# Second diffusion step of a four-layer graph network: kept weights from one VectorE pass over a mask that ScalarE makes in two passes

## The chip, the core and the metric

The kernel runs on one core of one Trainium2 chip. The metric is the device time in microseconds of one execution; the kernel before takes 2425.99 us, the median of three runs (2425.42 to 2428.23).

The engines are named as in the profile: PE is TensorE (matmul), PEld its weight loads, DVE is VectorE, ACT is ScalarE, POOL is GpSimd, SP issues the DMAs.

## The reference

Four layers on 2048 rows of 512 features, each with a layer norm and a ReLU ahead of it and a residual sum behind it: graph attention (L0), an adaptive diffusion in two steps (L1), a propagation over the mean of the adjacency and its transpose (L2), and a graph convolution (L3). The change lies in L1:

```python
def _adj_from_feats(Xa, W1, W2, W3):
    logits = (Xa @ W1) @ W2 @ (Xa @ W3).T          # 2048 x 2048
    order = argsort(-logits, axis=1)
    vals = take_along_axis(logits, order, axis=1)
    csum = cumsum(softmax(vals, axis=1), axis=1)
    k_i = sum(csum < 0.9, axis=1) + 1              # fewest largest entries that reach 0.9
    keep = arange(n)[None, :] < k_i[:, None]
    masked = scatter(order, where(keep, vals, -inf))
    return softmax(masked, axis=1)

for s in range(2):
    A = _adj_from_feats(Xa, W1, W2, W3)
    Xf = R @ Xf                                    # R: adjacency with a diagonal, rows divided by their sums
    Xa = A @ Xa
    Z = Z + (Xf @ U1s[s] + Xa @ U2s[s])
```

So for every row the kernel has to find the cut w, the smallest of the entries that are kept, and to scale the kept ones to the sum 1. Where several entries equal the cut, only as many of them count as it takes to reach 0.9.

## The kernel before, in words

The whole network is one program of stages, one after the other: attention, dense layers, `diffuse_first`, `diffuse_second`, and a last one for L2 and L3. The change is in `diffuse_second`, from about 1290 to 1987 us of the span, and in the helper `cut_among`, which both diffusion steps call.

`diffuse_second` works in turns p = -1 to 16, a turn for each tile of 128 rows (p = 0 to 15; -1 starts things, 16 is a tail). Each engine has its own program of turns, written out by hand, and semaphores hold them together: no scheduler moves anything. VectorE's program is written out for all turns, the others loop over pairs of them. Three tiles are in flight in a turn:

- of tile p + 2, TensorE makes the logits (L1614) and VectorE finds their row maximum (`row_max`, L1422);
- of tile p + 1, ScalarE takes the exponentials e (L1570) and then VectorE and ScalarE halve in on the cut together, five times: ScalarE counts what lies above a guess by a Sign pass with an accumulator (`count_above`, L1559) and sums it by a Relu pass (`sum_above`, L1565), VectorE decides from both where the next guess lies (`decide_cut`, L1441 to L1446, four small operations; the first waits for the Sign pass, the second for the Relu pass). The next two passes wait for that decision;
- of tile p, VectorE finds the exact cut (`refine`): it keeps the 8 largest of each of 32 groups of 64 columns among the weights below an upper bound (L1460, L1465), 256 candidates in all, halves in on them five times (L1470 to L1472) and picks the cut w (`cut_among`). It then makes z, the kept weights;
- of tile p - 1, TensorE turns z by transposes (L1630), four blocks of 512 columns; ScalarE copies each block's high half out of PSUM in 16 bits (`keep_high`, L1550), VectorE makes the low half (`split_low`, L1429), TensorE multiplies by the features (L1638). ScalarE copies the product to y, scaled by the inverse of the kept sum (L1585).

Beside that, TensorE does the sparse product with the adjacency for tile p (L1675) into the bank that ScalarE has just emptied into y, and two dense products: one from x_t, the turned features (copied by ScalarE, L1589, multiplied at L1682), one from x_t2 (L1604, L1649).

The end of `refine` is what the change rewrites. From the cut w, VectorE takes one pass over all 2048 weights (L1482) that writes z = e where e >= w, and sums it to sl. `share_ties` (L886 to L898) works out from sl, from the sum above the cut and from the target how many entries equal to the cut exist (count) and how many are kept, `frac` = kept / count, and the norm. ScalarE makes `signs`, the sign of e - w, in 8 bits (L1594): 1 above the cut, 0 at it, -1 below. A second pass by VectorE makes z = max(signs, frac) * z (L1496). A flag for each row says that the search failed: a group all of whose 8 candidates lie above the cut, or a sum that does not fit. TensorE adds the flags of a tile up (the vote, L1690), VectorE reads the vote and branches (L1499 to L1506): if a row is flagged, `narrow` searches the whole tile anew by 22 trips of a loop with a pass over all weights each. At last VectorE raises `cut_done` (L1508), for which TensorE's transposes of the next turn and ScalarE's next exponentials wait.

## Time and profile before

| what | value |
|---|---|
| median of three runs | 2425.99 us |
| lowest, highest | 2425.42, 2428.23 us |
| profiled execution, its own time | 2423.52 us |
| span, first to last instruction | 2421.6 us |
| busy: PE, DVE, ACT, POOL | 2022.5, 1507.1, 1075.8, 333.2 us |
| mean granted TensorE clock | 0.934 of full speed |

The profile shows one execution. A row of an order of time has the start in us from the span's start, the duration, the engine, the line of the kernel, the operation with what it writes and reads, and in brackets how long the engine stood still before it and what released it. A small operation on VectorE is followed by the next about 0.2 us later where that one needs its result. A pass with an accumulator is followed by a short read of that accumulator.

### The profile page before, as it was taken

The numbers are of one execution on the slowest core, as the hardware profiler recorded it, in microseconds if no ns is written. First come the engines' busy times: TensorE is split into PE (matmuls) and PEld (weight loads), VectorE is DVE, ScalarE is ACT, GpSimd is POOL, SyncE is SP. The second block draws the span as 40 slices with busy tenths as digits, with TensorE's granted clock in tenths as the row PEclk, the third lists the DMA queues.
The fourth block names the chain that finished last, engine by engine and source line by source line (L and its number), as shares of the span: only waits on it lengthen the run. The fifth ranks groups of instructions, "written<-read, shape, count | busy, mean of one in ns | idle before, by whom it ended". The sixth has DMA issues, their size and how long they took to land. (4 is left out here: it accounts for less than half of the span.)

```text
span 2421.6 us, 29999 instructions
## 1 busy us (share of the span) xinstructions
PE 2022.5 (84%) x9099; PEld 901.4 (37%) x9099; DVE 1507.1 (62%) x4286; ACT 1075.8 (44%) x1261; POOL 333.2 (14%) x493
## 2 busy tenths in 40 slices
PE   3969999997655899999993778787878767999999
PEld 1542222222233444444441333333333333444444
DVE  4128999995456766666642888888888858222311
ACT  1427777773123233332324776767767715311100
POOL 0001111110621111111111010101000008000120
PEclk9979999998877999999996889898999888999999
DMA  5411011002751000000005000000000018020001
GB/s 217 143 56 42 1 35 35 1 0 88 278 211 47 21 31 30 26 30 30 29 28 196 1 20 10 20 10 20 10 20 10 18 60 297 9 91 0 0 31 39
DMA packets 58977, 135.54 MB, mean 56 GB/s; under 512 B 6696, under 2 KB 13736, under 8 KB 54760
## 3 DMA queue, kind: packets, MB, share of 16 engines
q1 hardware_dynamic: 58576, 133.80, 15.6%
q8 instruction: 36, 0.59, 0.1%
q14 instruction: 77, 0.63, 0.1%
q10 hardware_dynamic: 288, 0.52, 0.1%
HBM read 95.44 MB, written 38.86 MB: 55 GB/s over the span
## 5 line engine op out<-in xcount | busy, mean ns | idle before, releaser
L533 DVE SCALAR_TENSOR_TENSOR arena<-arena,scratch 128x1024 f32<-128x1024 f32 x256 | 312.8, 1285 | 37.8 <-ACT arena L510 37.8
L510 ACT ACTIVATE arena<-arena,scratch 128x1024 f32<-128x1024 f32 x256 | 273.1, 1138 | 94.0 <-PE banks L582 83.8
L576 PE MATMUL banks<-arena,scratch 128*64 128x512 f32 x1024 | 240.0, 608 | 33.3 <-DVE arena L533 26.5
L1559 ACT ACTIVATE scratch<-arena 128x2048 int8<-128x2048 f32 x80 | 160.0, 2000 | 71.7 <-DVE arena L1446 69.4
L1243 PE MATMUL banks<-arena 128*128 128x512 f16 x768 | 175.2, 381 | 12.5 <-DVE arena L1087 12.5
L1638 PE MATMUL banks<-arena 128*128 128x512 f16 x768 | 173.8, 379 | 0.1
L1565 ACT ACTIVATE scratch<-arena 128x2048 int8<-128x2048 f32 x80 | 160.0, 2000 | 2.1
L1675 PE MATMUL banks<-arena 128*128 128x512 f16 x512 | 115.8, 385 | 40.9 <-ACT arena L1585 40.9
L576 PEld LDWEIGHTS banks<-arena,scratch 128*64 128x64 f32 x1024 | 68.7, 138 | 201.3 <-issue 140.6
L582 PE MATMUL banks<-arena,ones 128*32 128x512 f32 x1024 | 123.1, 598 | 0.0
L1261 PE MATMUL banks<-arena 128*128 128x512 f16 x512 | 116.9, 382 | 1.6 <-ACT arena L1179 1.6
L1243 PEld LDWEIGHTS banks<-arena 128*128 128x128 f16 x768 | 74.4, 98 | 113.8 <-DVE arena L1087 19.8
L1805 PE MATMUL banks<-arena 128*128 128x512 f16 x512 | 113.0, 379 | 0.0
L1849 PE MATMUL banks<-arena 128*128 128x512 f16 x512 | 110.7, 379 | 0.0
L1638 PEld LDWEIGHTS banks<-arena 128*128 128x128 f16 x768 | 75.1, 98 | 89.2 <-issue 9.1
L498 POOL COPY scratch<-arena 128x256 f32 (+1 forms) x64 | 60.1, 940 | 324.0 <-PE banks L582 324.0
L1630 PE MATMUL banks<-eye,arena 128*128 128x128 f32 x256 | 48.9, 341 | 62.0 <-DVEq L1508 62.0
L1087 DVE SCALAR_TENSOR_TENSOR arena<-banks,arena 128x512 f16<-128x512 f32 x64 | 42.8, 689 | 91.1 <-ACT arena L1150 91.1
L1675 PEld LDWEIGHTS banks<-arena 128*128 (+1 forms) x512 | 49.6, 99 | 101.9 <-issue 38.7
L1778 PE MATMUL banks<-arena 128*128 128x512 f16 x256 | 59.6, 388 | 29.7 <-DVE arena L1989 29.7
L1413 POOL TENSOR_TENSOR arena<-arena 128x512 f32<-128x512 f32 x16 | 20.2, 1265 | 441.6 <-DVE arena L1488 417.8
L1682 PE MATMUL banks<-arena 128*128 128x512 f32 x128 | 61.2, 622 | 21.3 <-DVE arena L1488 16.8
(316 smaller groups left out, 3414.4 us busy)
## 6 DMA issues: line engine op xcount, KB each, us to landing
arena<-in_adj_t SPq DMA_DIRECT2D x16, 1024.0 KB, 4.9
arena<-in_adj SPq DMA_DIRECT2D x16, 1024.0 KB, 8.7
arena<-u_rows SPq DMA_DIRECT2D x4, 2048.0 KB, 9.7
mean_rows<-arena SPq DMA_DIRECT2D x16, 512.0 KB, 5.8
x_rows<-arena SPq DMA_DIRECT2D x32, 256.0 KB, 3.2
y_rows<-arena SPq DMA_DIRECT2D x32, 256.0 KB, 2.0
arena<-y_rows SPq DMA_DIRECT2D x32, 256.0 KB, 3.0
arena<-mean_rows SPq DMA_DIRECT2D x16, 512.0 KB, 5.7
```

The lines of the kernel that those rows point to most:

```text
L510: act.activation(weights[:, slot * 4 + q, :], u_all[r % 2][:, q, :], ACT.Exp, bias=bias).then_inc(exp_done, 1)
L533: dve.scalar_tensor_tensor(w, w, d_at(m.dst_floor, t, quad * 4 + q), m.adj_t[:, t, half * HALF:(half + 1) * HALF], ALU.max, ALU.mult).then ...
L576: pe.matmul(ps_sum[pair][64 * q:64 * q + 64, c * BANK:(c + 1) * BANK], own[:, slot, (2 * pair + q) * HD:(2 * pair + q + 1) * HD], weights[ ...
L582: last = pe.matmul(ps_den[32 * q:32 * q + 32, c * BANK:(c + 1) * BANK], m.ones[:, :], weights[:, slot * 4 + q, c * BANK:(c + 1) * BANK], s ...
L1243: last = pe.matmul(ps_x, at[:, g % 2, a, j * P:(j + 1) * P], xf[:, 4 * g + j, b, :], start=first and a == b, stop=final and a == 1)
L1261: pe.matmul(ps_x, m.adj_t[:, j, tile_rows(p)], xf[:, j, k, :], start=j == 0 and k == 0, stop=False)
L1559: act.activation(junk, e_of[nxt], ACT.Sign, bias=of(nxt, NEG_C), accum_out=of(nxt, SIGNS)).then_inc(signed, 1)
L1565: act.activation(junk, e_of[nxt], ACT.Relu, bias=of(nxt, NEG_C), accum_out=of(nxt, RELUS)).then_inc(passed, 1)
L1638: last = pe.matmul(ps_x, at[:, g % 2, a, j * P:(j + 1) * P], v[:, 4 * g + j, b, :], start=first and a == b, stop=final and a == 1)
L1675: pe.matmul(ps_x, m.adj_t[:, j, tile_rows(p)], xf[:, j, k, :], start=j == 0 and k == 0, stop=False)
L1805: last = pe.matmul(m.bank(2 + lane), m.adj_t[:, j, bass.ts(t, P)], spread[:, j, k, :], start=j == 0 and k == 0, stop=j == NT - 1 and k == 1)
L1849: last = pe.matmul(m.bank(lane), m.adj_t[:, j, bass.ts(t, P)], halves[:, j, k, :], start=j == 0 and k == 0, stop=j == NT - 1 and k == 1)
```

## The change

In `diffuse_second`, four things:

- The sum of the kept weights (now `SL`, a column of `state` beside `TARGET`) is made from the 256 candidates and the sum above the upper bound, not by a pass over all weights. z is no longer written twice.
- ScalarE makes a second mask, `marks`, from `signs`, by a Relu pass: 0 below the cut, 1 at it, 30001 above, in 16 bits. VectorE then makes z = min(marks, frac) * e in one pass, where `frac` is now count / kept, 1 or more: above the cut the weights are lifted by frac, at the cut they stand as they are, and the norm is lifted with them. A lift over 63 is flagged, and so is a group whose eighth candidate equals the cut.
- `share_ties` is written out with the two counts side by side in one operation of two columns (`pair`).
- The order changes: on VectorE the third decision (k = 2) moves from behind the cut into `cut_among`, ahead of the passes over the candidates. On ScalarE the Sign pass of the second decision moves ahead of the fourth copy of a turned block, and the copy of x_t moves behind the marks.

`narrow`, the exact search, and the first step's code stay; the first step's `q_stage` only gets another address.

```diff
@@ cut_among
     chain.link(dve.tensor_tensor(cut, cut, eighth, ALU.max))
+    if between:
+        between()
     chain.count(dve.scalar_tensor_tensor(spare, cand, cut, cand, ALU.is_lt, ALU.mult))
@@ diffuse_first
-    q_stage = m.f32(188, P, parts=64)
+    q_stage = m.f32(199.5, P, parts=64)
@@ diffuse_second
+    marks = m.f16(160, N)
...
+    pair, halfway = wide[:, 54:56], wide[:, 56:58]
@@ diffuse_second, VectorE, refine
-                          row_table[:, 10:11], s_hi)
+                          row_table[:, 10:11], s_hi, lambda: decide_cut(p, lane, 2))
                 dve.tensor_scalar(of(lane, NEG_W), w, -1.0, None, ALU.mult).then_inc(w_found, 1)
-                decide_cut(p, lane, 2)
-                wait(dve, turned, p * 4)
-                chain.link(dve.scalar_tensor_tensor(z, e, w, e, ALU.is_ge, ALU.mult, accum_out=sl))
+                chain.link(dve.scalar_tensor_tensor(junk_c, cand, w, cand, ALU.is_ge, ALU.mult, accum_out=below))
+                chain.count(dve.tensor_tensor(of(lane, SL), below, s_hi, ALU.add))
                 if exists(p, 2):
                     row_max(p + 2, lane)
...
-                chain.link(dve.tensor_scalar(over, eighths, w, None, ALU.is_gt))
+                chain.link(dve.tensor_scalar(over, eighths, w, None, ALU.is_ge))
                 chain.count(dve.scalar_tensor_tensor(over, s_above, of(lane, MOST), over, ALU.is_ge, ALU.max))
-                share_ties(dve, chain, ties, target, of(lane, INV_NORM))
-                dve.scalar_tensor_tensor(flag, sl, of(lane, LEAST), over, ALU.is_lt, ALU.max).then_inc(flagged, 1)
-                dve.wait_ge(sign_done, p + 1)
-                chain.link(dve.scalar_tensor_tensor(z, signs, frac, z, ALU.max, ALU.mult))
+                chain.link(dve.reciprocal(w_inv, w))
+                chain.link(dve.tensor_scalar(pair, state[:, lane, TARGET:SL + 1], s_above, w_inv, ALU.subtract, ALU.mult))
+                chain.link(dve.tensor_tensor(pair, pair, halfway, ALU.add))
+                chain.link(dve.tensor_scalar(pair, pair, ROUND_UP, None, ALU.add))
+                chain.link(dve.tensor_scalar(pair, pair, -ROUND_UP, 1.0, ALU.add, ALU.max))
+                chain.link(dve.tensor_tensor(kept, pair[:, 0:1], pair[:, 1:2], ALU.min))
+                chain.link(dve.reciprocal(frac, kept))
+                chain.link(dve.tensor_tensor(frac, frac, pair[:, 1:2], ALU.mult))
+                chain.count(dve.scalar_tensor_tensor(over, frac, LIFT_MOST, over, ALU.is_gt, ALU.max))
+                chain.link(dve.scalar_tensor_tensor(norm, kept, w, s_above, ALU.mult, ALU.add))
+                dve.scalar_tensor_tensor(flag, of(lane, SL), of(lane, LEAST), over, ALU.is_lt, ALU.max).then_inc(flagged, 1)
+                chain.link(dve.tensor_tensor(norm, norm, frac, ALU.mult))
+                chain.link(dve.reciprocal(of(lane, INV_NORM), norm))
+                dve.wait_ge(marked, p + 1)
+                wait(dve, turned, p * 4)
+                chain.link(dve.scalar_tensor_tensor(z, marks, frac, e, ALU.min, ALU.mult))
                 decide_cut(p, lane, 4)
@@ diffuse_second, ScalarE, turn
                 keep_high(2)
+                count_above(1)
                 keep_high(3)
-                count_above(1)
                 sum_above(1)
...
-                if exists(p, 0):
-                    act.wait_ge(x_turned, p + 1)
-                    wait(act, first_done, p)
-                    act.activation(x_t, ps_t[0], ACT.Copy).then_inc(x_t_kept, 1)
                 count_above(3)
                 sum_above(3)
                 if exists(p, 0):
                     act.wait_ge(w_found, p + 1)
                     act.activation(signs, e_of[lane], ACT.Sign, bias=of(lane, NEG_W)).then_inc(sign_done, 1)
+                    act.wait_ge(sign_done, p + 1)
+                    act.activation(marks, signs, ACT.Relu, scale=MARK, bias=m.ones[:, 0:1]).then_inc(marked, 1)
+                    act.wait_ge(x_turned, p + 1)
+                    wait(act, first_done, p)
+                    act.activation(x_t, ps_t[0], ACT.Copy).then_inc(x_t_kept, 1)
                 count_above(4)
```

In the changed kernel the lines stand 6 further down on VectorE and 19 further down on ScalarE. The pieces below are of a middle turn, by each engine's order of instructions.

ScalarE before, from the Relu pass of the first decision to the Sign pass of the fifth; L1550 is the copy of a turned block, L1559 and L1565 are a decision's Sign and Relu pass, L1585 is y, L1589 x_t, L1594 the signs:

```order
L1565 ACTIVATE scratch,arena<-arena 128x2048
L1550 ACTIVATE arena<-banks 128x512 x2
L1559 ACTIVATE scratch,arena<-arena 128x2048
L1565 ACTIVATE scratch,arena<-arena 128x2048
L1559 ACTIVATE scratch,arena<-arena 128x2048
L1565 ACTIVATE scratch,arena<-arena 128x2048
L1585 ACTIVATE arena<-banks,arena 128x512
L1589 ACTIVATE arena<-banks 128x512
L1559 ACTIVATE scratch,arena<-arena 128x2048
L1565 ACTIVATE scratch,arena<-arena 128x2048
L1594 ACTIVATE scratch<-arena 128x2048
```

ScalarE now, from the third copy of a turned block to the copy of x_t; L1569 is the copy of a turned block, L1578 and L1584 are Sign and Relu pass, L1604 y, L1609 the signs, L1611 the marks, L1614 x_t:

```order
L1569 ACTIVATE arena<-banks 128x512
L1578 ACTIVATE scratch,arena<-arena 128x2048
L1569 ACTIVATE arena<-banks 128x512
L1584 ACTIVATE scratch,arena<-arena 128x2048
L1578 ACTIVATE scratch,arena<-arena 128x2048
L1584 ACTIVATE scratch,arena<-arena 128x2048
L1604 ACTIVATE arena<-banks,arena 128x512
L1578 ACTIVATE scratch,arena<-arena 128x2048
L1584 ACTIVATE scratch,arena<-arena 128x2048
L1609 ACTIVATE scratch<-arena 128x2048
L1611 ACTIVATE arena<-scratch,ones 128x2048
L1614 ACTIVATE arena<-banks 128x512
```

The second decision's Sign pass now stands between the third and the fourth copy, a pass is added behind the signs, and the copy of x_t stands behind it.

VectorE before, around the cut; L961 ends `cut_among`, L1479 hands the cut to ScalarE, L1441 to L1446 are the third decision, L1482 is the pass over all weights, L1422 the row maximum:

```order
L961 TENSOR_TENSOR arena<-arena 128x1
L1479 TENSOR_SCALAR arena<-arena 128x1
L1441 SCALAR_TENSOR_TENSOR arena<-arena 128x1
L1443 SCALAR_TENSOR_TENSOR arena<-arena 128x1
L1445 TENSOR_SCALAR arena<-arena 128x1
L1446 SCALAR_TENSOR_TENSOR arena<-arena 128x1
L1482 SCALAR_TENSOR_TENSOR arena<-arena 128x2048
L1422 TENSOR_REDUCE arena<-banks 128x1
```

VectorE now, at the same place; L964 ends `cut_among`, L1485 hands the cut over, L1486 is the pass over the candidates, L1487 the sum `SL`, L1428 the row maximum:

```order
L964 TENSOR_TENSOR arena<-arena 128x1
L1485 TENSOR_SCALAR arena<-arena 128x1
L1486 SCALAR_TENSOR_TENSOR arena<-qk_weight,arena 128x256
L1487 TENSOR_TENSOR arena<-arena 128x1
L1428 TENSOR_REDUCE arena<-banks 128x1
L1430 TENSOR_SCALAR arena<-arena 128x1
```

The third decision is gone from here, and a pass over 256 columns stands where one over 2048 stood.

## Rows read from the trace of the kernel before

**Rows 1.** Stretches by turn: window, length, busy PE, PEld, DVE, ACT, POOL, clock, DMA.
```profile
1327.40:1362.40 35.00, 19.69 (x65) 8.63 (x65) 30.29 (x128) 25.44 (x27) 2.68 (x6) 0.70 0.00 1
1362.40:1404.50 42.10, 32.83 (x137) 15.72 (x137) 34.63 (x131) 28.97 (x32) 3.10 (x7) 0.91 0.05 15
1691.00:1732.30 41.30, 32.40 (x137) 15.58 (x137) 34.21 (x131) 28.96 (x32) 3.11 (x7) 0.91 0.05 14
...
1896.10:1935.00 38.90, 32.18 (x129) 15.69 (x129) 31.09 (x129) 28.90 (x31) 3.12 (x7) 0.86 0.04 14
```

**Rows 2.** Waits, turns 1 to 14: who waited for whom, us in total, times, longest.
```profile
DVE arena L1443 <- ACT scratch L1565: 29.8, 15, 2.0
```

**Rows 3.** VectorE's order of time in one middle turn, from L1452 to L1452.
```profile
1691.07 0.22 DVE L1452 TENSOR_SCALAR arena<-arena 128x1 f32<-128x1 f32 x1 [1.00 <-DVEq L1506]
...
1701.37 0.69 DVE L1429 SCALAR_TENSOR_TENSOR arena<-banks,arena 128x512 f16<-128x512 f32 x1 [0.88 <-ACT arena L1550]
...
1706.38 0.16 DVE L1441 SCALAR_TENSOR_TENSOR arena<-arena 128x1 f32<-128x1 f32 x1 [0.44 <-ACT scratch L1559]
1708.57 0.16 DVE L1443 SCALAR_TENSOR_TENSOR arena<-arena 128x1 f32<-128x1 f32 x1 [2.04 <-ACT scratch L1565]
...
1713.94 0.48 DVE L951 SCALAR_TENSOR_TENSOR arena<-qk_weight,arena 128x256 int8<-128x256 f32 x1
...
1717.28 2.34 DVE L1482 SCALAR_TENSOR_TENSOR arena<-arena 128x2048 f32<-128x2048 f32 x1
...
1719.66 2.29 DVE L1422 TENSOR_REDUCE arena<-banks 128x1 f32<-128x2048 f32 x1
...
1724.13 0.20 DVE L1490 TENSOR_REDUCE arena<-qk_weight 128x1 f32<-128x32 f32 x1
...
1727.60 2.35 DVE L1496 SCALAR_TENSOR_TENSOR arena<-scratch,arena 128x2048 f32<-128x2048 int8 x1
...
1730.69 0.14 DVE L1499 TENSOR_SCALAR arena<-banks 1x1 int32<-1x1 f32 x1
...
1732.30 0.21 DVE L1452 TENSOR_SCALAR arena<-arena 128x1 f32<-128x1 f32 x1 [1.34 <-DVEq L1506]
```

**Rows 4.** ScalarE's order of time in the same turn.
```profile
1703.77 0.60 ACT L1550 ACTIVATE arena<-banks 128x512 f16<-128x512 f32 x1 [2.43 <-PE banks L1630]
1704.26 1.99 ACT L1559 ACTIVATE scratch<-arena 128x2048 int8<-128x2048 f32 x1
...
1706.38 2.00 ACT L1565 ACTIVATE scratch<-arena 128x2048 int8<-128x2048 f32 x1
...
1721.53 1.99 ACT L1594 ACTIVATE scratch<-arena 128x2048 int8<-128x2048 f32 x1
```

**Rows 5.** TensorE's order of time: turn 0's L1682, heads of turns 1, 10, 15, tail.
```profile
1345.44 6.26 PE L1682 MATMUL banks<-arena 128*128 128x512 f32 x8 [4.48 <-ACT arena L1589]
...
1362.35 1.97 PE L1630 MATMUL banks<-eye,arena 128*128 128x128 f32 x8 [3.52 <-DVEq L1508]
...
1732.25 1.97 PE L1630 MATMUL banks<-eye,arena 128*128 128x128 f32 x8 [4.32 <-DVEq L1508]
1734.01 4.76 PE L1649 MATMUL banks<-arena 128*128 128x512 f32 x8
...
1934.98 1.09 PE L1630 MATMUL banks<-eye,arena 128*128 128x128 f32 x8 [1.99 <-DVEq L1508]
...
1966.41 1.10 PE L1630 MATMUL banks<-eye,arena 128*128 128x128 f32 x8 [3.10 <-DVEq L1508]
1967.34 3.60 PE L1649 MATMUL banks<-arena 128*128 128x512 f32 x8
```

**Rows 6.** Stretches of 4.5 us at two heads, columns as in rows 1.
```profile
1732.20:1736.70 4.50, 4.45 (x12) 2.96 (x13) 4.29 (x13) 4.21 (x5) 1.84 (x6) 0.54 0.01 2
1966.40:1970.90 4.50, 4.49 (x17) 2.47 (x18) 1.29 (x2) 1.09 (x2) 0.00 (x0) 1.00 0.00 0
```

**Rows 7.** Groups by line, ScalarE's pass of 512 in the last stage.
```profile
L1860 ACT ACTIVATE arena<-arena,norm 128x512 f32<-128x512 f32 x16 | 13.0, 813 | 27.3 <-DVE norm L1964 27.3
```

More of the change, by code:

```diff
@@ L132 @@
 EXP_TOP = 1025.0
+LIFT_MOST, MARK = 63.0, 30000.0
 def halving(k):
@@ L931, in narrow, with cut_among @@
     assert chain.n == NARROW_LINKS
-def cut_among(dve, chain, held, cand, spare, junk, cols, c, target, steps, last_up, base):
+def cut_among(dve, chain, held, cand, spare, junk, cols, c, target, steps, last_up, base, between=None):
     (below, up, hi, reached, cut, s_cut, w, s_above, top8, sums8, cross8, ones8) = cols
@@ L1335, in diffuse_second @@
     ties = (w, sl, s_above, w_inv, count, neg_above, kept, frac, norm)
-    (NEG_MAX, TOTAL, TARGET, LEAST, NEG_TARGET, NEG_C, NEG_TOP, INV_NORM, SIGNS, RELUS, NEG_W, MOST) = range(12)
+    (NEG_MAX, TOTAL, TARGET, SL, LEAST, NEG_TARGET, NEG_C, NEG_TOP, INV_NORM, SIGNS, RELUS, NEG_W, MOST) = range(13)
+    pair, halfway = wide[:, 54:56], wide[:, 56:58]
     LOW, HIGH, COUNT, INNER = 1.4, 4.8, 5, 5
@@ L1362, in diffuse_second @@
             sem("search"), sem("fallback"), sem("w_found"), sem("sign_done"), sem("flagged"), sem("voted"), sem("cut_done"))
+        marked = sem("marked")
         turned, at_high, at_low, product = sem("turned"), sem("at_high"), sem("at_low"), sem("product")
@@ L1519, in turn @@
                         dve.memset(gain_table[:, k:k + 1], (wide_by - narrow_by) / EXP_TOP)
+                    dve.memset(halfway[:, 0:1], 0.4999)
+                    dve.memset(halfway[:, 1:2], 0.0)
                     dve.memset(neg_start, -start_at).then_inc(ready, 1)
```

## The prediction, made before the changed kernel was run

> **What bounds the kernel now.** The change touches one stage, the second diffusion step, 16 turns of one tile of 128 rows each. I read first the busy time cut at the start of each turn (the first VectorE instruction, L1452). Turns 2 to 13 take (1896.10 - 1404.50) / 12 = 40.97 us each; turn 0 takes 35.0, turn 1 42.1, turn 14 38.9 [rows 1]. In a turn of 41.3 VectorE is busy for 34.2 us, TensorE for 32.4, ScalarE for 29.0: no engine is full, but VectorE is the nearest.
>
> Then VectorE's own order of time through one turn, for its gaps. Taking L1452 at 1691.07 as zero, it stands still three times: 0.88 us before the third split (L1429), 0.44 before the second decision (L1441), 2.04 inside that decision (L1443), besides some 1.3 at the turn's end, where the verdict is loaded and branched on [rows 3]. Over the stage ScalarE's pass L1565 kept L1443 waiting 29.8 us in 15 waits [rows 2]. All else in the turn is one VectorE instruction behind another. So a turn is VectorE's chain, 41.23 us here, of which 3.36 are waits for ScalarE.
>
> ScalarE's order shows why: the fourth copy of a turned block (L1550) starts at 1703.77, when TensorE has turned it, and the Sign and Relu passes of the second decision stand behind it, at 1704.26 and 1706.38, though the decision that they need stands ahead of L1429's wait and so was made by 1701.37 - 0.88 = 1700.5 [rows 3, 4]. The first gap is TensorE's: after 4.32 us without work its first transposes take 1.97 and the product behind them 4.76, against 1.10 and 3.60 in the tail behind turn 15 [rows 5], at a granted clock of 0.54 and 1.00 [rows 6].
>
> **The change part by part, in a middle turn.**
>
> *VectorE's passes.* The sum over all 2048 weights (L1482 to L1422, 1717.28 to 1719.66) goes: -2.38. In its place one pass over 256 candidates, as L951 with 0.48 and a short read behind it, and one addition: +0.6. The last pass stays one pass, now on a mask of 16 bits and the weights, where L1496 had a mask of 8 bits and z: both old forms take 2.34 to 2.35, so I take 2.35 for the new one. The small operations from L1490 to L1496 take 3.47 us for 16 links; the new list has one link less and fewer of the two-step kind, by the spacing of its neighbours 3.21: -0.26. Together -2.03 [rows 3].
>
> *ScalarE's second decision.* Its Sign pass now stands ahead of the fourth copy, so only the Relu pass starts behind the copy, at 1703.77 + 0.49 = 1704.26 instead of 1706.38. L1443's answer comes 2.12 us earlier, and L1441's wait is gone [rows 3, 4].
>
> *TensorE's clock.* The vote will be at about 33.0 of the turn, the next turn's first transpose at 35.9 or 35.6: a gap of 2.6 to 2.9 us. Before turn 15 the gap was 1.99, before the tail 3.10, and the transposes ran in 1.09 and 1.10; after 3.52 and 4.32 in 1.97 [rows 5]. So I take the full level (2.4 GHz) for the head of each turn. It brings the transposes and the product to their end 1.99 us sooner (6.52 against 4.53 from start to end), which removes the 0.88 before L1429; VectorE then reaches L1441 at 13.8, and L1443 at 14.1 waits only 0.1, as the copy no longer holds the Relu pass. All three waits together: 3.36 - 0.10 = -3.26 us [rows 3]; without the faster head, 2.02 us.
>
> *Turn.* 2.03 + 3.26 = 5.29 us; 40.97 becomes 35.68.
>
> *What could eat it: ScalarE.* It gains a Relu pass of 2048, int8 to 16 bits, and loses none. No row has that form. From above 3.25, four times the 0.81 us of the dearest pass of 512 (L1860) [rows 7]; from below 1.99, that of L1594, the only pass of 2048 without an accumulator [rows 4], and a cheaper one would gain nothing, since VectorE ends the turn. I take 1.99, a row of the same size. In the new order of times: third decision 19.2 to 19.9 (moved ahead of the candidates' passes, where its data have just come: a Sign pass at 14.8 and 2.12 for each of two, 19.0), Sign and Relu for the fourth until 24.3, signs 24.2 to 26.2, marks to 28.2, the x_t copy to 28.7, then count, xs, sum until 33.3. VectorE reaches the last pass at 31.2, so the mask has 3.0 us to spare; it needs the last sum at 33.8, 0.4 spare. So the Relu pass may cost 2.4 before anything moves; at 3.25 it costs 0.85 in 14 turns, 12 us. Behind the waiting pass stand the fifth decision, the verdict and with it the next turn of all engines.
>
> [...]
>
> *x_t.* Its copy moves behind the marks, to 28.7; TensorE's first product (L1682) then runs to 32.4, the transposes of xs to 32.9, the vote to 33.0. The verdict's instruction comes at 34.3, so 1.2 us cover it. In turn 0 nothing does: there L1682 already waited for x_t, and ran 6.26 at the low level [rows 5]. By the same chain (third decision, two passes, signs, marks) x_t comes some 9 us later than its 1345.4, the vote at about 1361.6, where VectorE's verdict stood at 1360.8 (the turn's end at 1362.4 less the 1.6 from L1499 to L1452) [rows 1, 3]: with its way to VectorE about 1 us lost. In turn 15 ScalarE has no decisions to make; the late x_t holds the vote back about as much as VectorE gains there.
>
> *Sum.* Turns 2 to 13: 12 x 5.29 = 63.5. Turn 1, 42.1 to 35.7: 6.4. Turn 14 has no row maximum, so ScalarE's chain ends it, at 35.2 instead of 38.9: 3.7. Turn 15 +0.5, turn 0 -1.0. In all 73.1 us. The first step's staging buffer only changes its address. The profiled execution took 2423.5 (span 2421.6), 2.5 under the median; 2423.5 - 73.1 = 2350.4, and from the median of 2426.0 it is 2352.9. I say 2353.
>
> **The rivals.**
>
> *The clock stays at 1.2 GHz at the head of the turns.* For it: turns 1 to 14 start so, one of them after only 3.52 us; the new gap is just 0.2 to 0.5 us shorter than the 3.10 that did no harm, and a pause of 1.5 us ahead of L1682 is new. Against it: both heads behind a gap of up to 3.10 ran at 1.00 [rows 5, 6]. The head then costs 1.24 us a turn more (0.88 and the 0.36 that L1443 waits again); turn 14 gains 2.4, turn 1 5.2: 12 x 4.05 + 5.2 + 2.4 + 0.5 - 1.0 = 55.7, so 2370. [...]
>
> *ScalarE becomes the bound.* Not only by its new pass: each pass starts when a decision lands, and the spare is 0.4. At the upper price of the pass 2353 + 12 = 2365. Against it: it has 12 us idle in a turn [rows 1], and its passes differ by less than 0.05.
>
> *The gain does not come.* If TensorE's vote or a wait that I missed ends the turn where it ended before, the time stays near 2426. For it, only that x_t now comes late; against it, the 1.2 us of cover.
>
> *Slower: the fallback.* The test for a full group now takes "equal" too, and a lift above 63 is flagged as well; one flagged row sends its tile through the exact search. It is 22 trips of one pass of 2.38 and three small links (0.75), then seven passes and the shares: 69 + 17 + 3 = 89 us. It decides from one flagged row in the step: 2353 + 89 = 2442. Against it: no row of that search is in the trace, and by the reference's inputs no group holds more than 6 kept of its 8 candidates and no tie is lifted by more than 20.
>
> **How the numbers follow.** Forecast 0.62, half clock 0.18, ScalarE 0.09, no gain 0.05, fallback 0.06. A measurement of this kernel can tell 0.2%, 4.9 us, from no change; the first three cases are faster by over that: 0.89, same 0.05, slower 0.06. Below 2353 lie some 15 us: 0.75 us in a turn that the fourth decision's last link may not lose, and the small links at 0.3. Above lie half clock and the dearer pass together, 55.7 - 12 = 44, so 2382. Range 2338 to 2384.
>
> **What would show it.** In the changed profile: turns of 35 to 36 us; the wait before L1443's successor down to 0.1 to 0.5 from 2.04; granted clock near 1.00 in the first 4.5 us of a turn; the new Relu pass at 1.99; VectorE's wait for marks nil. It is wrong if turns are 37 at a head clock of 0.5 (the first rival), if VectorE waits for the fifth decision's sum (the second), if VectorE waits for the vote at the verdict (the third), or if instructions of the search appear (the last).

## The result, and the profile of the changed kernel

The changed kernel takes 2358.65 us (2357.21 to 2360.73, four runs); the kernel before, run beside it, 2425.7 (2423.61 to 2428.23). The ratio is 0.9724, with a 95% interval of 0.9707 to 0.9741: 67 us less. Forecast were 2353 and a range of 2338 to 2384.

The profiled execution took 2357.68 us (span 2355.9), 1.0 under the median. The step itself, from its first VectorE instruction to the end of its loop, went from 696.4 us (1291.18 to 1987.54 in the trace before) to 626.7 (1296.02 to 1922.72 now): 69.7 less, where the prediction has 73.1. The step also begins 4.84 us later, with nothing changed ahead of it; in the traces of the ten experiments it begins anywhere from 1290.24 to 1297.13, so that part is the run's.

The busy time cut at the start of each turn, in the columns of [rows 1] (turns 2 and 3, then the first 4.5 us of each, which answer [rows 6]):

```profile
1403.23:1438.97 35.74, 30.17 (x137) 14.23 (x137) 31.93 (x131) 30.73 (x33) 3.11 (x7) 1.00 0.06 17
1438.97:1475.20 36.23, 31.67 (x137) 15.41 (x137) 32.02 (x131) 30.72 (x33) 3.11 (x7) 0.95 0.06 17
1403.10:1407.60 4.50, 4.42 (x17) 2.41 (x18) 4.26 (x13) 4.17 (x5) 1.84 (x6) 1.00 0.00 0
1438.90:1443.40 4.50, 4.47 (x13) 2.96 (x14) 4.32 (x14) 4.25 (x5) 1.84 (x6) 0.62 0.01 2
```

Turns 2 to 13 take (1834.93 - 1403.23) / 12 = 35.98 us between their first instructions, where [rows 1] gave 40.97. ScalarE's share of a turn rises from 29 to 30.7 us, VectorE's falls from 34.2 to 32. The two short stretches are the point to see: the head of a turn, TensorE's first transposes and the product behind them, ran at a granted clock of 1.00 in turn 2 and of 0.62 in turn 3, and turn 3 is 0.5 us longer.

The waits of VectorE, turns 1 to 14 (who waited for whom, us in total, times, longest), to be held against [rows 2]:

```profile
DVE arena L1449 <- ACT scratch L1584: 5.9, 15, 1.6
DVE arena L1435 <- ACT arena L1569: 3.1, 7, 0.5
```

L1449 is the old L1443, with 5.9 us where 29.8 stood; L1435 is the old L1429. One more wait stands in every turn, that of its first instruction (L1458) for the load of the verdict and the branch on it, the 1.3 us or so that the prediction counted beside the three waits; it sums to 15.9 to 16.9 in every kernel below and is left out of their sums.

VectorE through turn 2, its head at the full clock, and two instructions of turn 3, its head at the lower one (start, us, line, operation, in brackets the wait ahead); answers [rows 3]:

```profile
1417.35 0.16 DVE L1449 SCALAR_TENSOR_TENSOR arena<-arena 128x1 f32<-128x1 f32 x1 [0.16 <-ACT scratch L1584]
...
1426.06 0.48 DVE L1486 SCALAR_TENSOR_TENSOR arena<-qk_weight,arena 128x256 int8<-128x256 f32 x1
...
1426.65 2.29 DVE L1428 TENSOR_REDUCE arena<-banks 128x1 f32<-128x2048 f32 x1
...
1430.29 0.91 DVE L1452 SCALAR_TENSOR_TENSOR arena<-arena 128x1 f32<-128x1 f32 x1
1431.12 0.20 DVE L1495 TENSOR_REDUCE arena<-qk_weight 128x1 f32<-128x32 f32 x1
...
1434.28 2.35 DVE L1513 SCALAR_TENSOR_TENSOR arena<-arena 128x2048 f32<-128x2048 f16 x1
...
1448.82 0.69 DVE L1435 SCALAR_TENSOR_TENSOR arena<-banks,arena 128x512 f16<-128x512 f32 x1 [0.44 <-ACT arena L1569]
...
1453.90 0.16 DVE L1449 SCALAR_TENSOR_TENSOR arena<-arena 128x1 f32<-128x1 f32 x1 [0.45 <-ACT scratch L1584]
```

In turn 2 one wait of 0.16 is left before the turn's end, where [rows 3] had 0.88, 0.44 and 2.04. The candidate pass (L1486) is followed by the next large pass 0.59 later, the list of small operations from L1495 to the last pass takes 3.16, and the last pass on the mask of 16 bits takes 2.35. In turn 3 the waits are 0.44 and 0.45.

ScalarE in turn 2, the answer to [rows 4]:

```profile
1412.68 2.00 ACT L1578 ACTIVATE scratch<-arena 128x2048 int8<-128x2048 f32 x1 [1.31 <-DVE arena L1452]
...
1414.68 0.58 ACT L1569 ACTIVATE arena<-banks 128x512 f16<-128x512 f32 x1
1415.16 1.99 ACT L1584 ACTIVATE scratch<-arena 128x2048 int8<-128x2048 f32 x1
...
1429.29 2.00 ACT L1611 ACTIVATE arena<-scratch,ones 128x2048 f16<-128x2048 int8 x1
1431.19 0.58 ACT L1614 ACTIVATE arena<-banks 128x512 f32<-128x512 f32 x1
...
1436.12 0.19 ACT L1584 ACTIVATION_READ_ACCUMULATOR scratch<-arena 128x1 f32 x1
```

The second decision's Sign pass (L1578) has begun by the time the fourth block is turned, and only the Relu pass (L1584) stands behind the fourth copy. The marks (L1611) take 2.00, the copy of x_t (L1614) comes at 1431.19, which is 28.0 in the turn, and the fifth decision's accumulator is read by 1436.31, 0.56 before VectorE's L1449, which takes it, starts at 1436.87.

TensorE, its order of time in turns 2 and 3, the answer to [rows 5] (L1650 is the old L1630, L1669 the old L1649, L1702 the old L1682):

```profile
1403.18 1.09 PE L1650 MATMUL banks<-eye,arena 128*128 128x128 f32 x8 [2.88 <-DVEq L1525]
1404.12 3.60 PE L1669 MATMUL banks<-arena 128*128 128x512 f32 x8
...
1431.83 3.70 PE L1702 MATMUL banks<-arena 128*128 128x512 f32 x8 [1.40 <-ACT arena L1614]
...
1435.89 0.19 PE L1710 MATMUL banks<-ones,arena 128*1 128x1 f32 x2
1438.93 1.95 PE L1650 MATMUL banks<-eye,arena 128*128 128x128 f32 x8 [2.84 <-DVEq L1525]
1440.67 4.46 PE L1669 MATMUL banks<-arena 128*128 128x512 f32 x8
...
1475.16 1.09 PE L1650 MATMUL banks<-eye,arena 128*128 128x128 f32 x8 [2.52 <-DVEq L1525]
1476.09 5.30 PE L1669 MATMUL banks<-arena 128*128 128x512 f32 x8
```

The heads of turns 2 and 3 stand behind a gap of the same size, 2.88 and 2.84 us. Behind the first the transposes take 1.09 and the product 3.60, behind the second 1.95 and 4.46. The head of turn 4, the last two rows, is low in part: transposes in 1.09, but the product in 5.30. In turn 2 the product of x_t waits 1.40 and takes 3.70; the vote (L1710) stands at 1435.89, VectorE reads it at 1437.38.

### The profile page after: what moved, and what is told of

Same layout as the page of the kernel before. It is cut to its first block and busy times, and to the rows that moved or that the text cites. A ratio compares the mean times of both kernels' runs of the same rounds, so it can differ in the third digit from the quotient of the medians.

```text
span 2355.9 us, 30034 instructions
## 1 busy us (share of the span) xinstructions
PE 2001.1 (85%) x9099; PEld 888.3 (38%) x9099; DVE 1473.1 (63%) x4288; ACT 1104.8 (47%) x1277; POOL 332.9 (14%) x493
## 5 line engine op out<-in xcount | busy, mean ns | idle before, releaser
L577 PE MATMUL banks<-arena,scratch 128*64 128x512 f32 x1024 | 239.8, 607 | 33.4 <-DVE arena L534 26.7
L1578 ACT ACTIVATE scratch<-arena 128x2048 int8<-128x2048 f32 x80 | 159.9, 1999 | 32.6 <-DVE arena L1452 30.3
L1584 ACT ACTIVATE scratch<-arena 128x2048 int8<-128x2048 f32 x80 | 159.9, 1999 | 1.7
L1702 PE MATMUL banks<-arena 128*128 128x512 f32 x128 | 61.4, 624 | 33.9 <-ACT arena L1614 33.9
L1153 ACT ACTIVATE arena<-banks 128x512 f16<-128x512 f32 x64 | 36.2, 593 | 93.4 <-PE banks L1238 93.4
L696 DVE TENSOR_TENSOR arena<-arena 128x2048 f16<-128x2048 f32 x16 | 41.3, 2594 | 57.3 <-DMA mean_rows<-arena 45.3
```

Source lines behind the costliest of these rows:

```text
L577: pe.matmul(ps_sum[pair][64 * q:64 * q + 64, c * BANK:(c + 1) * BANK], own[:, slot, (2 * pair + q) * HD:(2 * pair + q + 1) * HD], weights[ ...
L1578: act.activation(junk, e_of[nxt], ACT.Sign, bias=of(nxt, NEG_C), accum_out=of(nxt, SIGNS)).then_inc(signed, 1)
L1584: act.activation(junk, e_of[nxt], ACT.Relu, bias=of(nxt, NEG_C), accum_out=of(nxt, RELUS)).then_inc(passed, 1)
```

## The experiments

Which theories an expectation sets against each other stands in it. In each experiment the sum of waits is VectorE's in turns 1 to 14 of the profiled execution, by the view of waits cut at these turns as above; the time is the median of all its runs, from which the profiled one can differ by some us. Before, it is 29.8 + 12.0 + 6.1 = 47.9 us for ScalarE's answers (L1443, L1429, L1441); in the changed kernel 9.0, which is L1449 and L1435 above. Ratios are against the kernel before, run on the same chip. The theory is the prediction's, amended by the trace after: the time is VectorE's chain of work and waits; the exchange of passes gives back its 2 us only because the moved steps bring ScalarE's answers in time, and what is missing is the head's clock. Its main rival: VectorE's shorter list brings the gain by itself, and the moves matter little.

**ScalarE's old order of copy and Sign pass.**

```diff
@@ diffuse_second, ScalarE
                 keep_high(2)
-                count_above(1)
                 keep_high(3)
+                count_above(1)
                 sum_above(1)
```

> The changed kernel (2358.65 us) with the second decision's Sign pass put back behind the fourth copy of a turned block, nothing else undone. Theory 1 (the pass behind the copy is what VectorE waited for): the decision's answer comes 1.25 us later in a turn whose head runs at the full clock and about 2.5 later in one whose head runs at half, in 14 turns: 2376 to 2394, near 2385. Theory 2 (the gain is the pass that VectorE no longer makes; ScalarE's order is worth nothing): 2359, within 3 us.

Measured: 2379.51 us, ratio 0.9802 (0.9787 to 0.9817), 20.9 above the changed kernel. The largest of VectorE's waits:

```profile
DVE arena L1449 <- ACT scratch L1584: 26.5, 15, 2.0
```

and its second decision in two turns, behind a head at the lower clock and behind a full one:

```profile
1462.66 0.16 DVE L1449 SCALAR_TENSOR_TENSOR arena<-arena 128x1 f32<-128x1 f32 x1 [2.04 <-ACT scratch L1584]
...
1499.37 0.16 DVE L1449 SCALAR_TENSOR_TENSOR arena<-arena 128x1 f32<-128x1 f32 x1 [1.43 <-ACT scratch L1584]
```

With L1435 (3.9) and L1447 (3.5) the waits are 33.9, which is 24.9 more than the 9.0. Turns 1 to 14 of this profiled execution, which took 2386.72, are 25.8 us longer (529.0 against 503.3); by the medians it is 20.9. The 2.04 of the second decision is back behind a low head, 1.43 behind a full one, and the shorter passes of VectorE don't buy it off. A chain that is bound by VectorE's own work would have kept its gain.

**The third decision back behind the cut on VectorE.**

```diff
@@ diffuse_second, VectorE
-                          row_table[:, 10:11], s_hi, lambda: decide_cut(p, lane, 2))
+                          row_table[:, 10:11], s_hi)
                 dve.tensor_scalar(of(lane, NEG_W), w, -1.0, None, ALU.mult).then_inc(w_found, 1)
+                decide_cut(p, lane, 2)
```

> The changed kernel with the third decision put back behind the cut on VectorE. VectorE does the same work. Theory 1 (ScalarE's chain from the third decision to the fifth's sum has only some 0.5 us to spare): the fourth decision's passes, signs, marks, x_t and the fifth's passes all start some 3 us later, VectorE waits 2.6 us more a turn at the fifth decision's sum, 14 turns: near 2395. Theory 2 (a moved step costs and gives nothing, as all its instructions stay): 2359, within 3 us.

Measured: 2408.26 us, ratio 0.9926 (0.991 to 0.9941): 49.6 above the changed kernel, where 2395 was expected. VectorE's waits, with L1585 for the old L1584 and L1517 the read of the vote:

```profile
DVE arena L1449 <- ACT scratch L1585: 43.1, 42, 2.4
...
DVE arena L1517 <- PE banks L1711: 15.7, 13, 2.1
```

and TensorE in one turn:

```profile
1514.49 5.13 PE L1703 MATMUL banks<-arena 128*128 128x512 f32 x8 [4.43 <-ACT arena L1615]
```

The direction was expected, the size not. ScalarE's answers cost VectorE 43.1 in place of 9.0, and a second wait of 15.7 is added: signs, marks and then x_t come later, TensorE stands for 4.43 us ahead of the product of x_t, and this takes 5.13 in place of 3.70, so the vote comes late as well. 43.1 + 15.7 - 9.0 = 49.8 stands against 47.2 us by which turns 1 to 14 of the profiled execution are longer and 49.6 by the medians. The larger part is the prediction's second rival, ScalarE as the bound; the 15.7 are its third, TensorE's vote, which the changed kernel avoids by the 1.2 us that were counted.

**The copy of x_t back ahead of the fourth decision.**

```diff
@@ diffuse_second, ScalarE
+                if exists(p, 0):
+                    act.wait_ge(x_turned, p + 1)
+                    wait(act, first_done, p)
+                    act.activation(x_t, ps_t[0], ACT.Copy).then_inc(x_t_kept, 1)
                 count_above(3)
                 sum_above(3)
...
                     act.activation(marks, signs, ACT.Relu, scale=MARK, bias=m.ones[:, 0:1]).then_inc(marked, 1)
-                    act.wait_ge(x_turned, p + 1)
-                    wait(act, first_done, p)
-                    act.activation(x_t, ps_t[0], ACT.Copy).then_inc(x_t_kept, 1)
```

> The changed kernel with the copy of x_t put back in front of the third Sign pass's successor, where it was before the change. Theory 1 (late x_t keeps TensorE at work until shortly before the next turn, and so its clock up in half of the turns): the gap before a turn's head grows from 2.5 to 2.9 to some 4.4 us, all heads run at half, 7 turns lose 0.73 us each and turn 0 gains 0.3: near 2363.5. Theory 2 (x_t's place is a matter of ScalarE's order alone, and there it frees 0.4 us of a chain that is not waited for): 2358 to 2359.

Measured: 2377.86 us, ratio 0.9801 (0.9788 to 0.9814), 19.2 above the changed kernel, where 5 was expected. VectorE's largest wait, and TensorE at the head of one turn (lines of TensorE one higher):

```profile
DVE arena L1435 <- ACT arena L1569: 20.5, 14, 1.8
```

```profile
1512.10 1.97 PE L1651 MATMUL banks<-eye,arena 128*128 128x128 f32 x8 [4.12 <-DVEq L1525]
1513.86 5.48 PE L1670 MATMUL banks<-arena 128*128 128x512 f32 x8
```

With L1449's 7.4 the waits grew by 20.5 + 7.4 - 9.0 = 18.9, near the 19.2. With the product of x_t done early, TensorE stands 3.8 to 4.15 us ahead of each head of turns 2 to 14 and all of these start at the lower level (1.2 GHz): 1.97 for the transposes and in this turn 5.48 for the product. The price of a half-clock head is so not one number: 1.5 us at L1435 here, where the head takes 7.24 from its start to its end, 0.4 in the changed kernel, where it takes 6.20 in turn 3.

**The exchange of passes alone.** All three moves undone: the edits of the three experiments above, together.

```diff
@@ diffuse_second: ScalarE's copy ahead of Sign, VectorE's third decision behind the cut,
@@ ScalarE's copy of x_t ahead of the fourth decision
+                keep_high(3)
                 count_above(1)
-                keep_high(3)
...
-                          row_table[:, 10:11], s_hi, lambda: decide_cut(p, lane, 2))
+                          row_table[:, 10:11], s_hi)
...
+                decide_cut(p, lane, 2)
...
-                    act.activation(x_t, ps_t[0], ACT.Copy).then_inc(x_t_kept, 1)
```

> The changed kernel with all three moves undone (second decision's Sign pass behind the fourth copy, third decision behind the cut, x_t in its old place), so that only the exchange of the passes is left: one VectorE pass for two, one ScalarE pass more. Theory 1 (the exchange alone only hands the turn's end to ScalarE): by the order of time of the kernel before, decision 26.1, passes for the fourth until 30.5, signs until 32.4, marks until 34.4, count, xs and sum until 39.0, and VectorE, which has 2.03 us less to do and would reach the fifth decision at 36.9, waits there until 39.1; the turn stays at 41: within 8 us of 2426. Theory 2 (the parts add up: 2.03 us less VectorE work in each of 14 turns whatever the order): near 2397.

Measured: 2428.29 us, ratio 1.0003 (0.9993 to 1.0012). VectorE's largest wait, and its last two instructions with a wait in one turn, ahead of the turn's end:

```profile
DVE arena L1449 <- ACT scratch L1585: 62.8, 42, 2.0
```

```profile
1522.43 0.70 DVE L1449 SCALAR_TENSOR_TENSOR arena<-arena 128x1 f32<-128x1 f32 x1 [0.69 <-ACT scratch L1585]
...
1530.90 0.16 DVE L1449 SCALAR_TENSOR_TENSOR arena<-arena 128x1 f32<-128x1 f32 x1 [1.70 <-ACT scratch L1585]
```

With L1435 (11.6) and L1447 (7.2) it is 81.6 us of waits, 33.7 more than before: 2.4 us in a turn, all that VectorE saved (turns 1 to 14: 573.5 us, before 572.6). The old waits of 0.85, 0.44 and 2.04 are still there, and the two rows of the turn are new, 0.69 at the fourth decision and 1.70 at the fifth. ScalarE shows why:

```profile
1518.10 2.00 ACT L1579 ACTIVATE scratch<-arena 128x2048 int8<-128x2048 f32 x1 [2.90 <-DVE arena L1452]
...
1528.71 1.99 ACT L1585 ACTIVATE scratch<-arena 128x2048 int8<-128x2048 f32 x1
```

ScalarE idles for 2.90 us until the late third decision comes, and then has one chain, two passes of the fourth decision, signs, marks, two of the fifth, to 1530.8. The new Relu pass lies in that chain. So the exchange takes 2 us off VectorE and puts 2 us on ScalarE, and by itself it is worth nothing.

**ScalarE's order alone, in the kernel before.**

```diff
@@ kernel before, diffuse_second, ScalarE
                 keep_high(2)
-                keep_high(3)
                 count_above(1)
+                keep_high(3)
                 sum_above(1)
```

> The kernel before (2425.7 us) with one change: the second decision's Sign pass ahead of the fourth copy. Theory 1 (the waits of VectorE there were 0.44 and 2.04 us a turn, and all but 0.4 of them go; the gap before a head stays near 4 us, so the clock there stays at half): 14 x 2.1 = 29 us less, near 2396. Theory 2 (the new order only pays with the shorter VectorE chain behind it, since ScalarE's later passes then hold the turn): less than 10 us gained, above 2415.

Measured: 2397.01 us, ratio 0.9884 (0.9868 to 0.9899), against 2396 expected. VectorE's waits, lines of the kernel before:

```profile
DVE arena L1429 <- ACT arena L1550: 11.4, 12, 1.7
DVE arena L1443 <- ACT scratch L1565: 7.5, 15, 1.3
```

11.4 + 7.5 = 18.9, against 47.9 before: 29.0 us less waiting, 29.1 us less time. L1441's 6.1 are gone and L1443's 29.8 are 7.5; L1429's stay, since the heads stay at the lower clock for the most part.

**The marks pass twice.** The second pass writes 128 x 2048 values to a place that nobody reads.

```diff
@@ diffuse_second, ScalarE
+                    act.activation(m.f16(164, N), signs, ACT.Relu, scale=MARK, bias=m.ones[:, 0:1])
                     act.activation(marks, signs, ACT.Relu, scale=MARK, bias=m.ones[:, 0:1]).then_inc(marked, 1)
```

> The changed kernel with the new Relu pass of ScalarE made twice, the first time into columns that are not read. Theory 1 (ScalarE's chain has 0.46 us to spare before VectorE waits for the fifth decision's sum, by the profile of the changed kernel): a pass of 2.0 us more costs 1.5 us a turn in 14 turns, near 2380. Theory 2 (ScalarE stands still for several us in each turn, so a pass more is hidden): 2359, within 3 us.

Measured: 2392.53 us, ratio 0.986 (0.9845 to 0.9875), 33.9 above the changed kernel; 2380 was expected. TensorE in one turn, and the waits of VectorE:

```profile
1513.37 5.16 PE L1703 MATMUL banks<-arena 128*128 128x512 f32 x8 [3.29 <-ACT arena L1615]
```

```profile
DVE arena L1449 <- ACT scratch L1584: 23.4, 27, 2.4
...
DVE arena L1516 <- PE banks L1711: 12.1, 13, 2.1
```

2.0 us more on ScalarE cost 2.1 in a turn (mean of turns 2 to 13: 38.06 against 35.98), more than the 2.0 less 0.4 of spare. The fifth decision waits 1.5 in a turn, so its spare was 0.5, and then VectorE waits for the vote, 0.5 to 0.8 in most turns and 2.1 in two: x_t comes 2 us later, TensorE stands 3.29 us and its product takes 5.16 in this turn, 6.7 in those two. The spare of 0.4 was about right; that the same delay also reaches the vote was not in the working. Turn 0 pays 2.0 as well: turn 1 starts 73.4 us into the step (1369.61 - 1296.19), in place of 71.4.

**TensorE kept busy behind the vote.** Six products that are read by nobody.

```diff
@@ diffuse_second, TensorE, behind the vote
+                    for k in range(6):
+                        pe.matmul(ps_x, m.adj_t[:, k, 0:P], xf[:, k, 0, :], start=True, stop=True)
```

> The changed kernel with six more 128x128x512 products of 16 bits on TensorE behind each vote (1.3 us at full clock), written to the bank that is empty then and never read; the output is the same. Theory 1 (the 5.7 us by which the forecast of 2353 was missed are mostly heads at half clock, 7 of 14): the gap before a head falls to about 1.4 us, all heads run at the full clock, 7 x 0.73 = 5 us less: near 2353.5. Theory 2 (the miss lies elsewhere, the heads cost nothing that counts): 2358 to 2360.

Measured: 2351.65 us, ratio 0.9689 (0.9676 to 0.9702), 7.0 below the changed kernel although TensorE does more. The same head as in turn 3 above:

```profile
1438.75 1.09 PE L1650 MATMUL banks<-eye,arena 128*128 128x128 f32 x8 [1.44 <-DVEq L1525]
```

The gap is 1.44 in place of 2.84, and all heads of turns 1 to 14 run their transposes in 1.09 or 1.10. VectorE's waits are 3.8 us, all at L1449, and the turns 2 to 13 take 35.56 us on average, none of them with a low head. The clock of the heads was what the forecast lacked: nothing else was touched.

**The y sum ahead of the row maximum.** VectorE's addition into y, on which GpSimd's pass waits, stands first.

```diff
@@ diffuse_second, VectorE
-                if exists(p, 2):
-                    row_max(p + 2, lane)
                 if exists(p, -1):
...
                     dve.tensor_tensor(y, y, ps_u, ALU.add).then_inc(y_summed, 1)
+                if exists(p, 2):
+                    row_max(p + 2, lane)
                 decide_cut(p, lane, 3)
```

> The changed kernel with VectorE's sum of y put ahead of the row maximum instead of behind it, so that GpSimd's sum of y runs beside the row maximum and no longer beside the fourth decision, whose last instruction takes 0.90 there and 0.16 elsewhere. Theory 1 (VectorE gains 0.74 us a turn there, but then waits for the fifth decision's sum, which is 0.46 away): 13 x 0.46 = 6 us less, near 2352.5. Theory 2 (VectorE alone sets the turn): 13 x 0.74 = 9.6 less, near 2349. Theory 3 (the 0.90 is not GpSimd's doing): 2358 to 2360.

Measured: 2348.98 us, ratio 0.9682 (0.9669 to 0.9695), 9.7 below the changed kernel. In the changed kernel the last link of the fourth decision, one element in each row, took 0.91 us at 1430.29 in the order of VectorE above; the same operation elsewhere takes 0.16. Here all of them do (group by line: line, operation, count, busy, mean ns of one), and GpSimd's pass now lies beside the row maximum:

```profile
L1452 DVE SCALAR_TENSOR_TENSOR arena<-arena 128x1 f32<-128x1 f32 x80 | 12.8, 160 | 2.7
```

```profile
1425.89 1.27 POOL L1419 TENSOR_TENSOR arena<-arena 128x512 f32<-128x512 f32 x1 [20.16 <-DVE arena L1491]
```

```profile
1425.64 2.28 DVE L1428 TENSOR_REDUCE arena<-banks 128x1 f32<-128x2048 f32 x1
...
1428.65 0.16 DVE L1452 SCALAR_TENSOR_TENSOR arena<-arena 128x1 f32<-128x1 f32 x1
```

The row maximum takes 2.28 with GpSimd beside it and 2.29 without (1426.65 in the order of VectorE above). GpSimd's row in the changed kernel, for the same turn:

```profile
1429.91 1.27 POOL L1419 TENSOR_TENSOR arena<-arena 128x512 f32<-128x512 f32 x1 [22.55 <-DVE arena L1493]
```

The changed kernel has twelve such links of 0.90 or 0.91 (turns 2 to 13), and in turns 1 and 14 one of 1.2 to 1.3 at L1449; the kernel before has twelve of 0.90 as well. So the 0.75 us were a stall beside GpSimd, and not the operation's own length: the link issued 0.38 us behind GpSimd's addition and ended as that did, at 1431.2. The Trainium skill's page "SBUF — State Buffer" (Who interferes with whom) has this rule: a VectorE instruction with two inputs in SBUF and a GpSimd instruction that reads SBUF exclude each other, and the one that issues second waits until the first is finished. The two traces agree: the link's operands are all in SBUF and it was held; the row maximum, whose input is in PSUM, was not.

The VectorE chain then meets ScalarE, 0.35 us at the fifth decision in this turn: turns 1 to 14 of the profiled execution lose 10.0 us of the stall, wait 2.7 us more and are 7.6 us shorter, which lies between the two theories. The heads come after gaps of 2.07 to 2.42 and more of them are full.

**All three together.** The y sum first, x_t early, and nine products behind the vote, which are read by nobody.

```diff
@@ diffuse_second, TensorE, behind the vote; the other two edits as above
+                    for k in range(9):
+                        pe.matmul(ps_x, m.adj_t[:, k, 0:P], xf[:, k, 0, :], start=True, stop=True)
```

> The changed kernel with three edits: the sum of y ahead of the row maximum, the copy of x_t where it was before the change (it takes 0.5 us out of ScalarE's chain to the fifth decision), and nine filler products on TensorE behind each vote, for the gap that an early x_t would open. Theory 1 (with ScalarE's chain relieved VectorE alone sets the turn, and the fillers keep the clock up): 9.6 for y, 5 for the clock, near 2344. Theory 2 (ScalarE still holds VectorE at the fifth sum): 2350 to 2353. Theory 3 (the fillers do not hold the clock across the longer gap): near 2350 as well, but with the heads at half clock in the profile.

Measured: 2338.02 us (2334.93 to 2339.55), ratio 0.9635 (0.9621 to 0.9648): 3.6% under the kernel before and 20.6 us under the changed one. A middle turn, and TensorE at its head:

```profile
1537.80:1572.50 34.70, 32.16 (x146) 15.05 (x146) 31.18 (x131) 30.62 (x32) 3.12 (x7) 1.00 0.05 17
```

```profile
1537.82 1.09 PE L1651 MATMUL banks<-eye,arena 128*128 128x128 f32 x8 [1.05 <-DVEq L1525]
```

The turns take 34.66 to 35.02, the transposes at the heads of turns 2 to 14 are at 1.09 or 1.10, and the waits of VectorE are 3.5 us in all. The early x_t cost 19 us by itself; with the gap filled nothing of that shows. The time is 6 us below the 2344 expected: turns 1 to 14 give 16.0 us against the 14.6 that were added up, and turn 0 another 1.9, as x_t comes early there.

**Every tile through the exact search.** The bound on the lift is set so low that each tile is flagged.

```diff
-LIFT_MOST, MARK = 63.0, 30000.0
+LIFT_MOST, MARK = 0.5, 30000.0
```

> The changed kernel with the bound on the lift at 0.5 instead of 63, so that every row is flagged and each of the 16 tiles goes through the exact search. It prices the rival that the forecast named as the slower one: 89 us a tile by the rows of before, 16 x 89 = 1424 us, near 3780. If the exact search costs much less (below 20 us a tile, 2680), that rival could not have ended on the slower side from one tile.

Measured, in one run: 3866.86 us, so (3866.86 - 2358.65) / 16 = 94.3 us for a tile, against 89 estimated. The search's passes, grouped by line:

```profile
L916 DVE SCALAR_TENSOR_TENSOR arena<-arena 128x2048 f32<-128x2048 f32 x352 | 827.8, 2352 | 12.4
...
L917 DVE TENSOR_SCALAR arena<-arena 128x1 f32<-128x1 f32 x352 | 95.9, 273 | 12.9
```

352 / 16 = 22 trips in a tile, each 2352 + 273 ns and two small ones of 214 = 3.05 us, 67 us, as worked out (69). The trace of the changed kernel shows none of these lines, so the fallback's price was about right and its case did not come.

**All the runs by one sum.** The median time; then, from the profiled execution, the length of turns 1 to 14 (from the first instruction of turn 1 to that of turn 15), VectorE's waits in them, and what is left without these waits, us:

| kernel | time | turns 1 to 14 | waits for ScalarE | waits for the vote | left |
|---|---|---|---|---|---|
| before | 2425.7 | 572.6 | 47.9 | 0 | 524.7 |
| ScalarE's order alone | 2397.0 | 542.4 | 18.9 | 0 | 523.5 |
| exchange of passes alone | 2428.3 | 573.5 | 81.6 | 0 | 491.9 |
| third decision late | 2408.3 | 550.5 | 43.1 | 15.7 | 491.7 |
| marks twice | 2392.5 | 531.3 | 23.4 | 12.1 | 495.8 |
| copy ahead of Sign | 2379.5 | 529.0 | 33.9 | 0 | 495.1 |
| x_t early | 2377.9 | 522.8 | 27.9 | 0 | 494.9 |
| changed kernel | 2358.7 | 503.3 | 9.0 | 0 | 494.3 |
| filled | 2351.7 | 497.5 | 3.8 | 0 | 493.7 |
| y sum first | 2349.0 | 495.7 | 11.7 | 0 | 484.0 |
| all three | 2338.0 | 487.2 | 3.5 | 0 | 483.7 |

(Single waits of 1 us and less at other lines, at most 1.3 us together in a kernel, are left out.) The first two kernels have VectorE's old list, the others the new one. From "exchange of passes alone" to "filled" the last column lies 28 to 33 us lower than in the first two, and 14 turns of 2.03 us are 28.4: VectorE's saving is there in all of them, also where the time shows nothing of it. What differs is how much of it is waited away. Y first and all three lie lower by another 10 or so, and 10.0 of stall are gone there: twelve links of 0.90 that take 0.16, and one of 1.26 in turn 1.

## Why the prediction came out as it did, step by step

*VectorE's passes, -2.03.* Borne out by the rows: candidate pass 0.59 (0.6 taken), last pass 2.35 (2.35), the small list 3.16 (3.21). The kernels with and without the new list, set against each other without their waits, show 28 to 33 us for 14 turns.

*ScalarE's second decision, and the order.* Borne out: 2.04 became 0.16 at a full head, against 0.1 taken. ScalarE's order alone gave 29 us, the old order put back cost 21. What the prediction did not say is that the parts don't add: the exchange alone gives 0, this order alone 29, and both with the two other moves 67. Its two terms, 2.03 and 3.26, hold only for the full set, for which it had worked out ScalarE's order of times; neither is the worth of its part alone.

*TensorE's clock: the step that failed.* The prediction took the full level for the head of every turn, from two heads behind gaps of 1.99 and 3.10. The gaps ahead of turns 2 to 14 came out about as it said, 2.49 to 2.88, yet 7 of the 14 heads of turns 1 to 14 ran wholly or in part at the lower level (turns 3, 4, 6, 8, 10, 12 and 14). The turns from 2 to 13 with a full head (2, 5, 7, 9, 11, 13) take 35.63 us on average, against 35.68 forecast; the six others 36.32. So the forecast was the turn with a full head, and its first rival the other half of the turns, with a price that was too high for them: 0.70 us for such a head, not 1.24. Waits of 0.44 at L1435 and of 0.45 in place of 0.16 at L1449 make it up. The price goes with the head's length: from the start of the transposes to the end of the product it took 4.54 us at the full level, 6.20 in turn 3, 6.52 in that turn of the kernel before from which the 1.24 was read, and 7.24 in the turn shown with x_t early, where the turns take 37.46 on average, 1.83 more than with a full head. 6 x 0.70 = 4.2 is more than the whole lack of 63.5 - 60.0 = 3.5 in turns 2 to 13. Filling the gap brought 7.0 us back, with no other edit.

The Trainium skill's page "TensorE: Matmul & The Clock Gate" (HAM oscillation) tells of a loop whose gap between two bursts is long enough that TensorE is thrown back to the half rate in every pass. This trace agrees for about every second pass of the changed kernel; with the exchange of passes alone, where the gaps were 2.87 to 3.29, it agrees for each of turns 1 to 14, and with the gap filled to 1.5 or less for none.

*The Relu pass and ScalarE's slack.* Borne out: 2.00 (1.99 taken) for a source of 8 bits, where the bound above, from [rows 7], was 3.25. The marks are ready at 1431.3, the last pass starts at 1434.28: 3.0 to spare, as said. No wait of VectorE for marks stands in the trace. The doubled pass showed that the fifth decision had about 0.5 to spare (0.4 said), and in addition what the prediction had left out: the same delay moves x_t and then the vote.

*x_t.* The vote ends at 1436.1, 32.9 in the turn, and is read at 34.2: 1.3 of cover, 1.2 said. In turn 0 the vote held VectorE (1.34 in the trace after), but the turn lost 0.27, not 1.0: L1702 took 5.95 behind its wait and the vote stood at 1365.64, 33.4 in the turn, about as late as said, while VectorE too came later.

*The other turns.* Turn 1: 42.11 - 35.77 = 6.34 (6.4). Turn 14: 38.85 - 35.78 = 3.07 (3.7), its head at the lower clock. Turn 15 with the tail: 52.52 - 52.01 = 0.51 (0.5). With 60.0 and -0.27 that makes 69.7, the stage's 69.7.

*From the sum to the median.* 2423.5 - 69.7 + 4.84 (the later start) gives 2358.6 and so nearly the 2357.68 of the profiled run. Of the 5.65 us between the forecast and the median 3.4 are the step's and the rest is the scatter of the two profiled runs about their medians and the start. The 3.4 would be 4.1 if turn 0 had lost the 1.0 that was taken: that part of the nearness is luck.

*Rivals.* ScalarE as the bound, no gain and the fallback did not come about; the first two exist, though, one edit away: in the doubled marks, in the late third decision and in the exchange alone.

## What to carry to other kernels

An exchange that takes 2 us from one engine and gives 2 us to another pays only if the receiver's answers still come in time: look for what stands in the second engine's queue ahead of the answer that the first waits for, and move that first. Here the exchange alone was worth 0, the reorder alone 29 us, and all together 67. When a copy feeds TensorE, its place sets two things, when the last product ends and how long TensorE stands before the next burst; work kept close to the next burst, or products that nobody reads, paid for themselves (7 us), and a small operation that takes several times its usual length is worth asking what runs beside it on GpSimd (10 us).

## What the runs showed of the hardware that was not expected

- A gap of the same length went both ways. In the changed kernel the head behind 2.88 us ran at a granted clock of 1.00 and the one behind 2.84 at 0.62; with ScalarE's old order one head behind 2.08 took 1.97. With the exchange of passes alone gaps of 2.87 to 3.29 gave 1.97 ahead of each of turns 1 to 14, and in the kernel before one of 3.10 gave 1.10. In the eleven kernels of the table each head of turns 2 to 14 behind a gap of up to 1.61 us ran its transposes in 1.09 or 1.10, and each behind 3.8 us or more took 1.55 to 1.97 for them. What decides in between, and why it alternates, no experiment settled.
- The clock also falls inside a turn: eight products took 3.70 behind 1.40 us of standing, at a granted clock of 1.00, 5.16 behind 3.29 and 5.13 behind 4.43, both at 0.71, and up to 6.75 behind the same gaps in other turns, so a late operand is paid twice.
- A VectorE operation on one element in each row took 0.91 us in place of 0.16 while GpSimd ran an addition of 128 x 512, and a reduction of 128 x 2048 from PSUM beside the same addition lost nothing (2.28 against 2.29).
